# Pre-made first pairs, one key spectrum per batch, and a stored up product for the last MLP pair

**Trace summary.** How to read it: one execution, slowest core, us unless ns; L and a number is a source line. 1 busy time by engine, 2 the same in 40 slices (tenths; PEclk the granted TensorE clock), 3 DMA queues, 4 the chain that set the end, 5 groups by cost and what they waited for, 6 DMA issues and landing times. The chain is left out here.

```text
span 4404.4 us, 61337 instructions
## 1 busy us (share of the span) xinstructions
PE 4056.5 (92%) x19554; PEld 2324.7 (53%) x19554; DVE 2880.4 (65%) x6332; ACT 1806.2 (41%) x3555; POOL 813.1 (18%) x633
## 2 busy tenths in 40 slices
PE   8999999799997999899689999999999797899899
PEld 4455554566664555466355556565656353444454
DVE  4555454666665544348888888888898824888432
ACT  3343333355553111036665555556565602333100
POOL 0000000211112455510102130202121121100344
PEclk9999999899998999999789999999999898999999
DMA  3001010232223243488477989898989686444221
GB/s 143 29 29 43 29 35 28 103 109 99 101 96 136 106 160 160 194 296 273 164 272 239 325 286 327 273 321 291 315 292 303 240 276 210 134 140 143 88 96 67
DMA packets 206200, 767.61 MB, mean 174 GB/s; under 512 B 22785, under 2 KB 40578, under 8 KB 203906
## 3 DMA queue, kind: packets, MB, share of 16 engines
q1 hardware_dynamic: 205954, 764.45, 50.7%
HBM read 654.79 MB, written 84.41 MB: 168 GB/s over the span
## 5 line engine op out<-in xcount | busy, mean ns | idle before, releaser
L2464 PE MATMUL g_ps<-g_ring,g_xT 128*128 128x344 f32 x3584 | 1065.5, 459 | 91.1 <-ACT g_u L2353 38.0
L2464 PEld LDWEIGHTS g_ps<-g_ring,g_xT 128*128 128x128 f32 x3584 | 687.2, 193 | 460.8 <-ACT g_u L2353 39.1
L2543 PE MATMUL g_ps<-g_ring,g_sT 128*128 128x512 f32 (+1 forms) x1232 | 533.7, 593 | 3.5 <-ACTq L2379 1.9
L2365 ACT ACTIVATE g_spare_act<-g_high,g_small 128x1504 bf16<-128x1504 uint16 x256 | 394.5, 1542 | 310.5 <-DVE g_small L2123 186.4
L2365 ACT ACTIVATE g_spare_act<-g_low,g_small 128x1504 bf16<-128x1504 uint16 x256 | 394.4, 1543 | 167.9 <-DVE g_small L2123 154.0
L2543 PEld LDWEIGHTS g_ps<-g_ring,g_sT 128*128 128x128 f32 (+1 forms) x1232 | 232.2, 190 | 292.7 <-issue 290.5
L2096 DVE TENSOR_SCALAR_CACHE_REDUCE g_spare<-g_low,g_small 128x1248 uint16<-128x1248 uint16 x256 | 376.5, 1508 | 8.5 <-issue 4.8
L2096 DVE TENSOR_SCALAR_CACHE_REDUCE g_spare<-g_high,g_small 128x1248 uint16<-128x1248 uint16 x256 | 376.3, 1507 | 2.0 <-issue 0.5
L624 PE MATMUL a_ps<-a_wqkv,a_xT 128*128 128x512 f32 x768 | 337.8, 593 | 0.0
L560 ACT ACTIVATE a_probs<-a_ps,a_nmax 128x128 f32<-128x128 f32 x512 | 181.3, 366 | 215.4 <-DVE a_nmax L469 207.3
L2155 DVE TENSOR_TENSOR g_u<-g_u,g_ps 128x344 f32<-128x344 f32 x276 | 138.4, 510 | 161.9 <-PE g_ps L2464 131.8
(11 more groups left out here) (298 smaller groups left out, 6024.9 us busy)
## 6 DMA issues: line engine op xcount, KB each, us to landing
g_ring<-w_sums SPq DMA_DIRECT2D x256, 688.0 KB, 5.0
g_ring<-in_w_gu SPq DMA_DIRECT2D x192, 688.0 KB, 5.2
g_ring<-w_down_sums SPq DMA_DIRECT2D x160, 512.0 KB, 4.6
g_ring<-in_w_down SPq DMA_DIRECT2D x120, 512.0 KB, 4.5
x<-k_xr SPq DMA_DIRECT2D x80, 512.0 KB, 2.9
k_xn<-x SPq DMA_DIRECT2D x80, 512.0 KB, 5.5
k_xr<-x SPq DMA_DIRECT2D x64, 512.0 KB, 6.1
m_blocks<-in_w_gu SPq DMA_DIRECT2D x16, 1376.0 KB, 9.3
```

Of the source, the lines that this page charges most:

```text
L2365: nc.scalar.activation(spare_act[:, p, :], keys[:, p, DVE_COLS:I], ACT.Sign, scale=-1.0, bias=trial[:, p:p + 1], accum_out=signs[:, p:p + 1])
L2464: last = nc.tensor.matmul(PS[:, bank, 0:WIDE], xT[:, half, a, c, :], ring[:, slot, c * WIDE:(c + 1) * WIDE], start=(c == 0), stop=(c == HC ...
L2543: last = nc.tensor.matmul(PS[:, DOWN_BANK[k], :], sT[0:q, DOWN_PRODUCTS[k][0], c + h, :], ring[0:q, slot, h * BANK:(h + 1) * BANK], start= ...
```

**Old kernel.**

- median time of 3 runs: 4408.68 us
- profiled execution: 4406.19 us
- its span: 4404.4 us
- TensorE (PE) busy: 4056.5 us, 92%
- VectorE (DVE) busy: 2880.4 us, 65%
- ScalarE (ACT) busy: 1806.2 us, 41%
- GpSimd (POOL) busy: 813.1 us, 18%
- mean granted TensorE clock: 0.962 of full speed

**Reference program.**

```python
x = x + self_attention(layernorm(x))
x = x + window_attention(layernorm(x), ctx)
x = x + lora_mixture(layernorm(x))
x = x + sparse_mlp(layernorm(x))
x = x + autocorrelation(layernorm(x), ctx, ctx)
x = x + routed_linear(layernorm(x))

# sparse_mlp
s = silu(x @ w_gate.T)                            # 2752 wide
s = s with the half of smallest |s| set to 0, per token
y = (s * (x @ w_up.T)) @ w_down.T

# autocorrelation, per head dimension, L = 128
corr = ifft(fft(q) * conj(fft(k))).real
w, idx = top_k(corr, 9); w = softmax(w)
out[t] = sum_i w[i] * v[min(idx[i] + t, L - 1)]   # k and v are both ctx
```

**Patch.** Three things are changed. First, each stage loads, measures and normalises the first pair of the stage behind it as if it were a ninth pair of its own, and the next stage only passes its semaphores for it. Second, autocorrelation makes the 256-point even spectrum of the keys once per batch and uses it both for the correlation and for the values; the separate even value transform (`VE`), its copy and its crossing are gone, the keys are transformed two batches ahead into two slots, the mean is left out of the inverse, and the order of the work of a batch is rearranged on each engine. Third, in the last MLP pair the up product is stored whole, as in the first pair, and made while the last counting steps run; it is multiplied in four steps, and the transposes follow it.

```diff
         for p in range(2):
             self.load_one(sp, it, p)
+    def made_before(self, it):
+        return is_first(it) and self.carry.stage > 0
+
     def load_one(self, sp, it, p):
-        if is_first(it) and self.carry.stage > 0:
-            sp.wait_ge(self.carry.ahead[p], 16 * self.carry.stage)
+        if self.made_before(it):
             sp.nop().then_inc(self.landed[p].full, 16)
             return
         sp.wait_ge(self.landed[p].free, self.landed[p].turn(it))
-        sp.dma_start(self.xn[:, p, :], rows(self.x_in, it, p)).then_inc(self.landed[p].full, 16)
+        source = rows(self.x_out, 0, p) if isinstance(it, int) and it == PAIRS else rows(self.x_in, it, p)
+        sp.dma_start(self.xn[:, p, :], source).then_inc(self.landed[p].full, 16)
     def vector(self, v, it):
         for p in range(2):
...
             self.apply_one(v, it, p)
     def stats_one(self, v, it, p):
+        if self.made_before(it):
+            v.nop().then_inc(self.var_ready[p], 1)
+            return
         v.wait_ge(self.landed[p].full, self.landed[p].turn(it))
         norm_stats(self.nc, v, self.xn[:, p, :], self.st[:, p, :], self.var_ready[p])
     def apply_one(self, v, it, p):
+        if self.made_before(it):
+            v.nop().then_inc(self.ready[p], 1)
+            return
         v.wait_ge(self.rstd_ready[p], it + 1)
         norm_apply(self.nc, self.xn[:, p, :], self.xn[:, p, :], self.st[:, p, :]).then_inc(self.ready[p], 1)
     def pool(self, pool, it):
         for p in range(2):
+            if self.made_before(it):
+                pool.nop().then_inc(self.rstd_ready[p], 1)
+                continue
             pool.wait_ge(self.var_ready[p], it + 1)
             norm_power(self.nc, self.st[:, p, :], self.nhalf[:, :]).then_inc(self.rstd_ready[p], 1)
...
                         store(it - 1, 1)
                 each_batch(sp, step)
-                carry.load_ahead(sp, norm, x_out)
                 store(PAIRS - 1, 1)
             @block.gpsimd
...
                     for g in range(2, SIDE):
                         taken(g, at("t0b", it, p, last)[g - 2])
                     normalise(b, 1)
-                    if not last:
-                        norm.apply_one(v, it + 1, p)
+                    norm.apply_one(v, it + 1, p)
                     if more:
                         for i in range(3):
                             rotate(b + 1, i, 1 - p, at(f"qkv{i}", it, p, last))
...
+                        if left:
+                            some(1)
                         v.wait_ge(y_added, 4 * j)
+                        if not left:
+                            v.wait_ge(down_read, READS * j)
                         for q in range(STEPS):
-                            gate_step(j + 1, 1 - half, q, next_late)
+                            if left:
+                                gate_step(j + 1, 1 - half, q, next_late)
+                            else:
+                                whole_up_step(j, q, next_late)
                         for _ in range(COUNTS):
                             next_late(None)
                     if first or second:
...
-                            nc.vector.tensor_tensor(part, part, first_up[:, p, 0:I], ALU.mult)
-                        v.drain().then_inc(h_ready, 4 * STEPS)
-                    counts = iter(range(COUNTS_BEHIND_FIRST if first else COUNTS_EARLY if left == 2 else COUNTS if left else 0))
+                    if first or not left:
+                        for q in range(STEPS):
+                            for p in range(2):
+                                n = slice(2 * q * WIDE, 2 * (q + 1) * WIDE)
+                                part = s[:, 2 * half + p, n]
+                                nc.vector.tensor_tensor(part, part, first_up[:, p, n], ALU.mult)
+                            v.drain().then_inc(h_ready, 4)
+
+                    counts = iter(range(COUNTS_BEHIND_FIRST if first else COUNTS_EARLY if left else 0))
                     def some_next(n):
                         for _, at in zip(range(n), counts):
                     if left:
                         begin(j + 1, 1 - half)
-                    if not first:
+                    if left and not first:
                         for q in range(STEPS):
                             weighed(j, q)
-                            if not left and q == 0:
-                                threshold()
-                                sizes(half, 0)
-                                keep(half, 0)
-                                sizes(half, 1)
-                                v.wait_ge(y_added, 4 * j)
-                                up_step(j, q, lambda at: keep(half, 1) if at == 0 else None)
-                            else:
-                                up_step(j, q, lambda at: some_next(1))
+                            up_step(j, q, lambda at: some_next(1))
                     some_next(1)
-                    if left == 2:
+                    if left:
                         for p in range(2):
                             norm.stats_one(v, j + 2, p)
...
+                                act.wait_ge(y_added, 4 * j)
+                            up_p1(j, q, False)
                             some(3)
                     some(COUNTS)
-                    counts = iter(range(COUNTS_BEHIND_FIRST if first else COUNTS_EARLY if left == 2 else COUNTS if left else 0))
+                    counts = iter(range(COUNTS_BEHIND_FIRST if first else COUNTS_EARLY if left else 0))
                     def some_next(n):
                         for _, at in zip(range(n), counts):
                             count(j + 1, at)
-                    if first:
+                    if first or not left:
                         for n in range(EARLY):
                             h_taken(j, n)
                     else:
                         act.wait_ge(down_read, READS * j)
                         for q in range(STEPS):
-                            if q == 0 and not left:
-                                act.wait_ge(y_added, 4 * j)
-                            up_p1(j, q)
+                            up_p1(j, q, True)
                             some_next(COUNTS_IN_UP - 1)
                             for n in TURN_IN_UP.get(q, ()):
                                 h_taken(j, n)
...
                     if left:
                         gate(j + 1, 1 - half)
                     up(j, half, left)
-                    if is_first(j):
+                    if is_first(j) or not left:
                         for n in range(EARLY):
-                            turn_h(j, half, n)
+                            turn_h(j, half, n, True)
                     pe.wait_ge(sT_ready, len(TURNS) * j + EARLY)
                     for i, (k, c, n) in enumerate(DOWN):
                         slot, use = down_load(j, i, left)
...
+
+                for p in range(2):
+                    cross_keys(p, p)
                 routed.load(sp)
                 def step(b, it, p, last):
+                    norm.load_one(sp, it + 1, p)
+                    sp.wait_ge(vf_ready, b + 1)
+                    cross(vf[:, 0, :], vf[:, 1, :], vf_crossed)
                     if not last:
-                        norm.load_one(sp, it + 1, p)
+                        load_kv(it + 1, p)
+                        cross_keys(b + 2, p)
                     sp.wait_ge(x_tile[p].free, x_tile[p].turn(it))
                     sp.dma_start(xr[:, p, :], rows(x_in, it, p)).then_inc(x_tile[p].full, 16)
                     if p == 1:
                         store(it, 0)
                     elif not is_first(b):
                         store(it - 1, 1)
-                    if not (last and p == 1):
-                        cross_keys(b + 1)
-                    for i in range(2):
-                        sp.wait_ge(vf_ready[i], b + 1)
-                        cross(vf[:, 2 * i, :], vf[:, 2 * i + 1, :], vf_crossed[i])
-                    if not last:
-                        load_kv(it + 1, p)
                 each_batch(sp, step)
-                carry.load_ahead(sp, norm, x_out)
                 store(PAIRS - 1, 1)
...
+                    norm.stats_one(v, it + 1, p)
                     if not is_first(b):
                         v.wait_ge(wprod_read, b)
-                    for i in range(2):
-                        v.wait_ge(vf_crossed[i], 32 * (b + 1))
-                        for j, (bank, turn) in enumerate(at(f"w{i}", it, p, last)):
-                            t = slice(j * BANK, (j + 1) * BANK)
-                            v.wait_ge(full[bank], turn)
-                            nc.vector.tensor_tensor(wprod[:, 2 * i, t], PS[:, bank, :], vf[:, 2 * i, t], ALU.mult)
-                            nc.vector.tensor_tensor(wprod[:, 2 * i + 1, t], PS[:, bank, :], vf[:, 2 * i + 1, t], ALU.mult
-                                                    ).then_inc(free[bank], 1)
-                    v.drain().then_inc(wprod_ready, 1)
-
```

(100 more changed lines are left out.)

123 lines of the change are left out of this document (61 added, 62 removed).

**Predicted.** TensorE was taken to bound nearly all stages, with VectorE co-binding autocorrelation. Gains of 30 (autocorrelation), 20 (last MLP pair), 3 (first pair) and 15 (boundaries) sum to 68 us, so 4408.7 becomes about 4341 us, range 4312 to 4372.

**After the run.** Faster: a run takes 1.0% less time than it did.

The kernel with the change takes 4363.27 us (median of 4 runs, 4362.08 to 4365.26), against 4408.98 us for the kernel before (4 runs); the ratio is 0.9898, with a 95% interval of 0.9881 to 0.9915. The profiled execution has a span of 4360.5 us.

The account below looks back on a forecast made before the run.

Parts of the forecast that it names:

- The last MLP pair: Last MLP pair: counts run under the up product, removing TensorE's 29.8 us wait; 10 us tail exposed, net gain 20 us.
- The first MLP pair: First MLP pair: the 41.1 us wait loses about 3 us, as the multiplication is cut in four.
- The stage borders: TensorE's waits for first normalised rows shrink: 5 us at each of two boundaries, 5 at the others together, 15 us.
- Autocorrelation: Autocorrelation stage: one value transform goes and VectorE's waits shrink, a batch falls from 26.2 to 24.2 us, gaining about 30 us.
- The strongest way to be slower: Autocorrelation batches grow 3 us, VectorE chained behind ScalarE's exponentials and key copies; last MLP gain eaten; 4425 us; slower 0.02.

**Why the prediction was right in direction and range, and wrong in one term.**

The forecast was 4341 us (4312 to 4372); 4363.3 us was measured. It was a sum of four gains, 68 us, of which three came about and the largest did not. That the time still fell into the range owes something to luck: without the largest gain the sum is 38 us and the time 4371 us, 1 us inside the upper end. The other three gave 37.9 of the 43.9 us between the two profiles, and 5.6 us came from places that the sum did not name, 2.5 of them in window attention and 1.5 in the rest of the MLP stage.

**The last MLP pair, forecast 20 us: 22.2 us, the main cause of the gain.** Before, all counting steps and the mask stood ahead of the last up product, and TensorE was idle for 29.8 us (the row is `PE g_ps L2464 <- ACT g_u L2353: 38.0, 2, 29.8`). With that product stored whole and made meanwhile, the wait shrinks to one of 8.7 us in front of the transposes. With the MLP stage alone put back, the kernel took 4395.1 us, 31.8 us more than with the whole change, and the wait was back at 32.7 us. The part is worth more beside the rest of the change than alone, since the next stage's first pair is now normalised between the last pair's counting steps: the old MLP stage took 1794.9 us with that work and 1789.8 us without, the new one 1764.1 us with it and 1763.5 us without.

**The first MLP pair, forecast 3 us for a multiplication cut in four: 2.0 us** up to its down product (a wait of 41.1 us became 38.3).

**The stage borders, forecast 15 us for first pairs normalised ahead: 13.7 us in the gaps.** TensorE's gaps between the stages fell from 56.1 to 42.4 us; 10.3, 9.9, 11.3 and 5.7 us of barrier and first loads stay at four of them, as foreseen. Another 2.5 us came within window attention, which had waited 3.5 us for normalised rows. With every stage normalising its own first pair again the gaps were 55.7 us.

**Autocorrelation, forecast 30 us: 0.4 us. This is the step that failed.** The stage is 436.8 us before and 436.4 us after; with it alone put back the kernel took 4366.9 us and the stage 436.5 us. Three things were wrong in the estimate of 26.2 us a batch falling to 24.2:

- The base was too high. 26.2 us came from dividing the stretch of the lag products by 15; counted from weights to weights the mean is 26.0 us over 15 batches, three of which, at the start, take 29.7, 27.5 and 26.7 us. The other twelve take 25.5 us on average. The forecast of 24.2 us fits the undisturbed batches after (24.1 and 24.5 us in turn), so only 1.2 us could be gained in each. The slow batches at the start stayed slow (84.0 us before, 84.3 after).
- The batch was read as the larger of two busy times plus waits that would shrink, and is a chain. VectorE finishes the weights, TensorE turns them, ScalarE copies them, TensorE transforms them, then the lag products, then the second transform, and only then can VectorE go on with its products, the top lags and the next weights. The removed transform stood outside most of it, in the place where TensorE now waits about 1.1 us for the weights. Making the remaining value transform twice, 1.85 us more of TensorE, lengthened a batch by 0.9 us; taking 1.0 us out of VectorE's work lengthened its wait by 1.0 us and the batch by nothing.
- The clock fell in the later batches. TensorE's granted clock fell from 2.4 to 1.2 GHz in short dips in three of the twelve later batches, which took 26.2, 26.2 and 25.8 us; before, none of the twelve was slow. In the first of them the weight transform near the head of the chain took 3.42 us and not 1.98, where the granted clock read 0.55 and 0.60 in two stretches of 2 us. In eight profiles the dips go with TensorE's wait for the weights. The four kernels in which it waits some 1.1 us in every later batch (the whole change, the MLP stage put back, each stage normalising its own first pair, the residual sum cut short) have three, three, three and two later batches of about 26 us. The four in which it waits 0.2 to 0.6 us (the kernel before, autocorrelation put back, the value transform made twice, the second weight transform ahead of the lag products) have none, and with the last of these the stage took 427.5 us. TensorE was busy for 263.9 of 300 us with the dips, and for 275.8 and 267.1 us in the two changed kernels without them. That the wait brings the dips is how these runs read; none changed that wait alone. The Trainium skill, "TensorE: Matmul & The Clock Gate", section "What's actually happening", says that a gate sets the clock by how busy the engine has been recently. This trace agrees for the long waits: TensorE had six idle stretches of over 3 us in the stage, four in its first 92 us and two in its tail, and the clock stood at half in or right behind each of them. The three later dips have no such stretch ahead of them.

What the twelve batches gained, 9.4 us, was then nearly all given back: 0.4 us in the first three, the rest at the ends. Ahead of the first weights 3.2 us: ScalarE copies the second batch's keys before the first lags, and those keys come out of TensorE behind the lag products, so the lags are copied 20.2 us after the stage's first product and not 15.5. In the tail, from the last weights on, 5.4 us: the add and the new measuring of the next stage's rows stand on VectorE there, the granted clock is at half from about 4049 to 4056 and 4059 to 4066 us, and the last 16 products take 9.8 us where they took 7.1. With every stage measuring its own first pair again, so without that work in this tail, the tail took 23.4 us and the last 16 products 7.1. So up to 2.5 of the 5.4 us go with the measuring, but the tail scatters: it took 25.1 us in the kernel with the MLP stage put back, whose autocorrelation stage is the same. The order at the head was not undone alone.

The Trainium skill, "Perfetto Trace Analysis", section "Identifying the Most-Contended Engine", says to take the engine with the highest occupancy and "Optimize this engine first." It judges TensorE by other measures than its busy share. Of the engines it judges by occupancy, that is VectorE here, 89% busy; the measurement differs, as 1.0 us less of its work a batch left the batch at 24.1 us.

The strongest way to be slower, a batch that grows by 3 us behind ScalarE's later exponentials, did not come: VectorE has no wait for them.

**What to carry to other kernels.**

When two engines are each 85 to 90% busy, ask for the chain that runs once per step through all of them, and price a removed instruction by whether it stands in that chain; if it stands where its engine waits anyway, it buys a longer wait and perhaps a lower clock. Take the length of a step from steady steps one by one and not from a mean that includes the start. Work that only one boundary case (the last pair) leaves in front of an idle TensorE can be worth more than a change to every step: here 22 us for one pair against 0.4 us for sixteen batches.

**What the runs showed of the hardware.**

Filler on TensorE can cost far less than its busy time: 4 more products in each of 16 batches of autocorrelation, some 30 us of TensorE work, lengthened the stage by 1.9 us only. About 1.1 us of each batch's 1.85 fell into a wait, no later batch took 26 us any more, and the first three steps and the tail were 2.3 and 2.9 us shorter. The twelve later steps alone grew by 6.2 us.

The mixture stage has the same work in every kernel here and took 455.6, 458.9 (three times), 464.4, 464.5, 466.7 and 467.8 us in eight profiles. In the four long ones the granted clock stood at half in one stretch over the first 15 to 16 us of the stage, and TensorE then waited 3.8 to 4.3 us for VectorE (`m_h`), a wait that the other four do not have; in those it stood at half for the first 3.5 us or so, and in three of them again for some 7 us a little later. This scatter of up to 12 us is larger than what the autocorrelation edits do, so those were judged by their own stage in each trace and not by the median alone.
